# Storing three bfloat16 parts of q and k once, in place of three times, and setting the mask rows ahead of the first store

### Which function is being tuned?

```python
xn = _layernorm(x)
# attention, causal; S = 256, H = 16, d = 8
h = xn @ W1 + b1                                   # q, k, v of every head
w = einsum('bhqd,bhkd->bhqk', q, k) / sqrt(d)
w = softmax(w * mask - (1.0 - mask) * 1e6)
attn = einsum('bhqk,bhkd->bhqd', w, v) @ Wp + bp
# experts
scores = softmax(xt @ wg)
top_scores, sel = top_k(scores.T, 512)             # each expert picks its tokens
routed = xt[token_idx] * top_scores
h = silu(routed @ w1) * (routed @ w3)
out = zeros.at[token_idx].add(h @ w2)
return x + attn + out
```

### What does the change do?

Each part of q and k is stored once: one DMA for each part and batch in place of two with three copies each. A load of half a batch is six DMAs in place of two: for each part a q block, whose 8 channel rows are read three times by a repeating source, and a k block; a row is 8 heads x 256 tokens, 4 KB. The mask rows of both buffers are set by the same DMAs, all six ahead of the first store, in place of six for each buffer between the stores. VectorE fills the constants of the mask rows (18 memsets) at its start, in place of GpSimd. GpSimd's selects of the mask rows stand ahead of the reciprocal deviations of chunks 1 and 2, two of them ahead of chunk 0's. VectorE takes the statistics of chunks 2 and 3 and the first rest of batch 0 earlier.

```diff
-        qk_rows = nc.dram_tensor("qk_rows", (B, 2, PARTS * PARTS, P, S), BF16).ap()
+        qk_dram = nc.dram_tensor("qk_parts", (B, 2, PARTS, P, S), BF16).ap()
-            def store_part(n, i):
-
-                for t in range(2):
-                    rows = qk_rows[n, t].rearrange("(i j) r t -> i r j t", i=PARTS)[i] if t == 0 else \
-                        qk_rows[n, t].rearrange("(i j) r t -> j r i t", i=PARTS)[i]
-                    sp.dma_start(rows, qk_parts[:, n % 2, t, i, :].unsqueeze(1).broadcast_to([P, PARTS, S])
-                                 ).then_inc(parts_out[n % 2], 16)
...
                 sp.wait_ge((part0_up, part1_up, part2_up)[i], n + 1)
-                store_part(n, i)
+                sp.dma_start(qk_dram[n].rearrange("q i p t -> i p q t")[i],
+                             qk_parts[:, n % 2, :, i, :]).then_inc(parts_out[n % 2], 16)
...
-                sp.wait_ge(parts_out[n % 2], 32 * PARTS * (n // 2 + 1))
+                sp.wait_ge(parts_out[n % 2], 16 * PARTS * (n // 2 + 1))
                 heads = slice(8 * half, 8 * half + 8)
-                for t, aug in ((0, q_aug), (1, k_aug)):
-                    rows = qk_rows[n, t].rearrange("c (a d h) t -> a c d h t", a=2, d=D)[half]
-                    sp.dma_start(aug[0:KS, n % 2, heads], rows).then_inc(qk_in[n % 2][half], 16)
+                k = qk_dram[n, 1].rearrange("j (a d h) t -> a d j (h t)", a=2, d=D)[half]
+                for i in range(PARTS):
+                    rows = slice(i * PARTS * D, (i + 1) * PARTS * D)
+                    q = qk_dram[n, 0, i].rearrange("(a d h) t -> a d (h t)", a=2, d=D)[half]
+                    sp.dma_start(q_aug[rows, n % 2, heads].rearrange("p h t -> p (h t)"),
+                                 q.unsqueeze(1).broadcast_to([D, PARTS, 8 * S])).then_inc(qk_in[n % 2][half], 16)
+                    sp.dma_start(k_aug[rows, n % 2, heads].rearrange("p h t -> p (h t)"),
+                                 k).then_inc(qk_in[n % 2][half], 16)
...
-                    sp.dma_start(aug[at:at + count, slot],
-                                 rows[:, t, :].unsqueeze(1).broadcast_to([count, HEADS, S])).then_inc(mask_in[slot], 16)
+                    sp.dma_start(aug[at:at + count].rearrange("p b h t -> p (b h) t"),
+                                 rows[:, t, :].unsqueeze(1).broadcast_to([count, 2 * HEADS, S])).then_inc(mask_in, 16)
...
-            for i in range(PARTS):
-                set_mask(0, i)
-                store_qk(0, i)
-            load_qk(0, 0)
-            load_qk(0, 1)
-            for i in range(PARTS):
-                set_mask(1, i)
-                store_qk(1, i)
-            load_qk(1, 0)
-            load_qk(1, 1)
+            for i in range(3):
+                set_mask(i)
+            for n in range(2):
+                for i in range(PARTS):
+                    store_qk(n, i)
+                load_qk(n, 0)
+                load_qk(n, 1)
...
-            find_rstd(0)
-            find_rstd(1)
             pool.wait_ge(mask_set, 18)
...
-            find_rstd(2)
...
+            find_rstd(0)
...
+            find_rstd(1)
+            find_rstd(2)
             find_rstd(3)
...
+                    dve.memset(fine[:, t, :, i], value).then_inc(mask_set, 1)
+                    dve.memset(group[:, t, :, i, :], value).then_inc(mask_set, 1)
...
+            find_stats(2)
             normalize(1)
-            find_stats(2)
             take_first_k()
+            find_stats(3)
+            rest(0)
             normalize(2)
-            rest(0)
-            find_stats(3)
             last_part_first_batch()
```

More of the change, by code:

```diff
@@ L185, in attention_moe_block @@
         mask_rows_up = sem("mask_rows_up")
-        mask_in = [sem("mask_in0"), sem("mask_in1")]
+        mask_in = sem("mask_in")
         v_set = sem("v_set")
@@ L353, in load_qk, with set_mask @@
                                  zero16[:].unsqueeze(1).broadcast_to([PARTS, 8, S])).then_inc(qk_in[n % 2][half], 16)
-            def set_mask(slot, i):
+            def set_mask(i):
                 rows, at, count = ((fine_rows, KM, FINE), (group_rows, KM + FINE, GROUPS),
@@ L450, in _ @@
                                pattern=[[0, TILES], [1, NE]], channel_multiplier=-1).then_inc(consts_up, 1)
[L454 to L461, removed]
             def find_rstd(c):
@@ L573, in first_part @@
                 if n >= 2:
-                    act.wait_ge(parts_out[n % 2], 32 * PARTS * (n // 2))
+                    act.wait_ge(parts_out[n % 2], 16 * PARTS * (n // 2))
                 act.activation(qk_parts[:, n % 2, :, 0], qk_f[:, n % 2], ACT.Copy).then_inc(part0_up, 1)
@@ L697, in _ @@
         def _(dve):
+            fine = fine_rows[:].rearrange("p t (j r) -> p t j r", r=4)
+            group = group_rows[:].rearrange("p t (g j r) -> p t g j r", j=4, r=4)
+            for i in range(4):
+                for t, value in ((0, 2.0 ** (78 - 52 * i)), (1, -(2.0 ** (52 * i - 109)))):
+                    dve.memset(fine[:, t, :, i], value).then_inc(mask_set, 1)
+                    dve.memset(group[:, t, :, i, :], value).then_inc(mask_set, 1)
+            dve.memset(order_rows[:, 0, :], 1.0).then_inc(mask_set, 1)
+            dve.memset(order_rows[:, 1, :], -(2.0 ** 21)).then_inc(mask_set, 1)
             def find_stats(c):
@@ L1099, in nat_unit @@
                 ps = nat_ps[v % 2]
-                if n == 1 and v == 0:
-                    pe.wait_ge(mask_in[1], 96)
                 if v in (0, 6):
-                    pe.wait_ge(qk_in[p][q // 2], 32 * (n // 2 + 1) + 16 * (n // 2))
+                    pe.wait_ge(qk_in[p][q // 2], 96 * (n // 2 + 1) + 16 * (n // 2))
                 if n > 0 or v >= 2:
@@ L1245, in _ @@
             pe.wait_ge(k_set, 32)
-            pe.wait_ge(mask_in[0], 96)
+            pe.wait_ge(mask_in, 96)
             pe.wait_ge(wp_in, 32)
```

### What does the profiler show before the change?

The page is one execution under the profiler, slowest core; times in us unless marked ns, Lnnn a source line. Parts: engine busy times, 40 slices in busy tenths (PEclk is TensorE's granted clock), DMA queues, the critical chain, the costliest instruction groups (busy, mean ns, idle before and its releaser), DMA issues.

```text
span 277.0 us, 4965 instructions
## 1 busy us (share of the span) xinstructions
PE 193.9 (70%) x1801; PEld 135.5 (49%) x1801; DVE 176.1 (64%) x518; ACT 115.0 (42%) x222; POOL 112.8 (41%) x119
## 2 busy tenths in 40 slices
PE   0817356487368745879887896796988689878671
PEld 0616234364245524655644755465565555647441
DVE  4774987867964788666637772676576468455213
ACT  5322001442452553534524563344553455354650
POOL 8734400101110140514383485755848478452600
PEclk9977755555675785888979999599999999999997
DMA  6564874848977653414351537344546354130454
GB/s 187 118 143 111 201 181 133 266 136 234 302 212 205 174 167 95 107 38 113 69 127 31 147 50 175 44 84 113 89 128 101 68 143 72 20 33 1 43 152 151
DMA packets 47618, 34.39 MB, mean 124 GB/s; under 512 B 3338, under 2 KB 44778, under 8 KB 47594
## 3 DMA queue, kind: packets, MB, share of 16 engines
q1 hardware_dynamic: 41530, 29.55, 38.6%
q0 software_dynamic: 5632, 4.33, 12.1%
q10 hardware_dynamic: 432, 0.20, 0.3%
HBM read 17.31 MB, written 14.75 MB: 116 GB/s over the span
## 4 chain that ended last, share of the span: by engine, by line
PE 23%; issue 18%; POOL 11%; DVE 7%; ACT 4%; DMA 3%; DVEq 0%; POOLq 0%; ACTq 0%
POOL xg L521 5%; POOL expert_sum L533 5%; PE gate_ps L1190 4%; PE misc_ps L1200 4%; PE pv_ps L1153 3%; PE up_ps L1192 3%; DMA xg<-token_table,tok_index 2%; PE misc_ps L1210 2%; DVE row_m L824 1%; PE pv_ps L1157 1%; ACT probs L650 1%; DVE before L921 1%; DMA q_aug<-mT 1%; PE nat_ps L1114 1%; PE misc_ps L1180 1%
## 5 line engine op out<-in xcount | busy, mean ns | idle before, releaser
L824 DVE TENSOR_REDUCE row_m<-nat_ps 128x2 f32<-128x512 f32 (+1 forms) x96 | 64.6, 685 | 32.0 <-PE nat_ps L1116 24.3
L650 ACT ACTIVATE probs<-tr_ps 128x512 f32<-128x512 f32 x96 | 56.6, 595 | 51.5 <-PE tr_ps L1134 31.8
L533 POOL DMA_INDIRECT expert_sum<-y_sb,tok_index x32 | 52.6, 1644 | 48.6 <-ACT y_sb L621 41.3
L521 POOL DMA_INDIRECT xg<-token_table,tok_index x32 | 32.0, 999 | 24.7 <-DVE tok_index L927 15.9
L494 POOL TENSOR_TENSOR qk_parts_sb<-qk_rest,qk_parts_sb 128x512 bf16<-128x512 f32 x7 | 8.1, 1155 | 62.4 <-ACT qk_parts_sb L580 62.4
L954 DVE SCALAR_TENSOR_TENSOR silu<-tanh_g,gate_ps 128x512 f32<-128x512 f32 x16 | 11.0, 687 | 22.6 <-ACT tanh_g L665 22.6
L1132 PE MATMUL tr_ps<-q_aug,k_aug 123*128 123x128 bf16 x128 | 23.9, 239 | 1.6 <-DMA q_aug<-mT 1.4
L1114 PE MATMUL nat_ps<-k_aug,q_aug 72*128 72x128 bf16 x128 | 24.6, 244 | 0.5 <-DVE row_m L824 0.5
L1116 PE MATMUL nat_ps<-k_aug,q_aug 123*128 123x128 bf16 x128 | 24.8, 245 | 0.0
L1134 PE MATMUL tr_ps<-q_aug,k_aug 75*128 75x128 bf16 x128 | 24.1, 240 | 0.0
L1153 PE MATMUL pv_ps<-probs,v_aug 128*32 128x256 f32 x256 | 23.5, 444 | 0.2 <-ACT oT L658 0.2
(11 more groups left out here) (167 smaller groups left out, 375.1 us busy)
## 6 DMA issues: line engine op xcount, KB each, us to landing
qk_rows<-qk_parts_sb SPq DMA_DIRECT2D x48, 192.0 KB, 3.6
q_aug<-qk_rows SPq DMA_DIRECT2D x16, 288.0 KB
k_aug<-qk_rows SPq DMA_DIRECT2D x16, 288.0 KB
w_sb<-w SPq DMA_DIRECT2D x24, 128.0 KB, 2.4
token_table<-xn SPq DMA_DIRECT2D x4, 272.0 KB, 4.2
x_nat<-x SPq DMA_DIRECT2D x4, 256.0 KB, 3.7
expert_sum<-x_bias SPq DMA_DIRECT2D x4, 256.0 KB, 4.5
q_aug<-fine_rows SPq DMA_DIRECT2D x2, 256.0 KB
```

Of the source, the lines that this page charges most:

```text
L521: pool.indirect_dma_start(out=xg[:, e % 2, s, :], out_offset=None, in_=table[:, :], in_offset=bass.IndirectOffsetOnAxis(ap=tok_index[:, e, ...
L533: pool.indirect_dma_start(out=acc[:, :], out_offset=bass.IndirectOffsetOnAxis(ap=tok_index[:, e, s:s + 1], axis=0), in_=y_sb[:, e % 2, s, ...
L650: act.activation(probs[:, s % 6, :], tr_ps[s % 2][:], ACT.Exp).then_inc(exp_up, 1)
L824: dve.tensor_reduce(dst, nat_ps[v % 2][:].rearrange("p (h k) -> p h k", h=heads), AX_X, ALU.max).then_inc(nat_max, 1)
```

### What were the times without the change?

| | before |
|---|---|
| median of 3 runs | 276.4 us (275.66 to 279.04) |
| the profiled execution: time, span | 278.78 us, 277.0 us |
| TensorE, VectorE busy | 193.9 us (70%), 176.1 us (64%) |
| ScalarE, GpSimd busy | 115.0 us (42%), 112.8 us (41%) |
| mean granted TensorE clock | 0.839 |
| hardware DMA queue of SyncE (q1) | 41530 packets, 29.55 MB, 38.6% of 16 engines' span |
| under 2 KB, of 47618 DMA packets | 44778 |

### What did the forecast say?

It took two chains meeting at the first score matmul, loads and VectorE, to bound the start: 0.33 plus 1.6, about 1.9 us gained and carried on, perhaps another microsecond at the gathers. Forecast 273.5 us, range 269.5 to 277.2.

### Did it help?

Run time went up by 1.6%.

The kernel became slower: 283.36 us median of ten runs after the change, 279.63 us before, timed beside each other; the ratio is 1.0165 with a 95% interval of 1.0098 to 1.0232. (The ratio leaves out runs in which the chip was disturbed, so it is not the quotient of the two medians.) The profiled execution took 282.28 us, with a span of 280.5 us against 277.0 before, at a mean granted clock of 0.847 against 0.839.

A forecast was written before the change was run, and what follows sets the result against it.

The forecast's parts named there:

- the start: Up to the first score matmul: 0.33 us from the loads plus 1.6 us from VectorE's order, about 1.9 us gained.
- some 5 us of it: Start: shorter stores and 4 KB rows take batch 0's loads off the path, but only 0.33 us counts by itself.
- strongest way to the other side: Start: six mask DMAs queue before the first store; k landing at 32 us or later means about 277.5 us.
- VectorE's order: Start: earlier statistics remove the fourth chunk's 1.25 us wait for GpSimd's deviation, the rest runs back to back; 1.6 us estimated.
- The start is carried on: Until 93 us bit search and TensorE take turns, so an earlier start persists; six load issues have slack; no separate size.
- Lighter traffic for the gathers: At the gathers: lighter DMA traffic may give another microsecond.

### Why was the prediction wrong?

It forecast 273.5 us, with a range up to 277.2, from the 276.4 us then known for the kernel before: 1% faster. Ten runs each put the kernel before at 279.63 us and the changed one at 283.36, 1.65% slower (interval 1.0098 to 1.0232).

**The main cause.** The mask rows of both buffers stand in SyncE's one queue ahead of the first store of q and k. They are 1.5 MB; before, 0.5 MB stood ahead of the first store and another 0.25 MB between the stores. Issuing them takes SyncE until 21.6 us, with single DMAs of up to 2.89 us, though the first part was ready to be stored at 13.5 us; the loads, which wait for the stores, are issued at 29.88 us in place of 23.68, and VectorE's first row maximum starts at 37.0 us in place of 31.5. Moved alone into the kernel before, with its old stores and loads, the mask rows made it 3.8% slower (ratio 1.0379, interval 1.0283 to 1.0476). Put back alone in the changed kernel, so that the second buffer's rows follow batch 0's loads, they left a kernel 2.1% faster than before (0.9792, interval 0.9757 to 0.9827).

**The step that failed.** The prediction summed the start to 1.9 us gained; it was 5.5 us lost. The sum had no term for the mask rows, and it took the loads to be off the path altogether ("some 5 us of it"), from shorter stores and 4 KB rows. In the changed kernel the loads were the path: VectorE waited 9.00 us for scores that waited for k. The loads' rows had been 4 KB already (2,816 packets of 2 to 8 KB in both profiles), and from the first issue to use the loads take 6.5 us, about as long as the 7.2 us before; issuing six DMAs is 4.1 us of it, issuing two was 1.65 us. The stores did get shorter (by the median 2.1 us from issue to landing in place of 3.6 us), and at the start that was lost in the queue behind the mask rows.

**The term that was named and mis-sized.** The mask rows ahead of the first store were the prediction's strongest way to the other side, with k landing "at 32 us or later" and 277.5 us as the price. That condition was met, but the price was worked out for 32 us, and the first score matmul used k at 36.4 us. What counts is not that six DMAs stand in front but the time of their data. Rows of 32 partitions moved at about 180 GB/s, rows of 8 partitions at about 50, with half of the DMA engines' time in use. With the 8-partition rows joined into rows of 16 partitions the rate was 100 GB/s, the first row maximum started at 31.9 us, and the kernel was faster than before (0.9916, interval 0.986 to 0.9972), with all mask rows still in front. The rates could have been read in the trace of the kernel before, where half of the rows lay behind the first stores. Its DMA rate in 40 slices from 8 to 30 us:

```profile
GB/s 57 26 26 24 70 215 196 158 163 161 240 254 233 76 64 64 209 46 222 235 113 70 72 210 39 214 249 88 0 0 0 67 67 209 186 156 191 230 213 202
```

The slices of 158 to 215 (10.8 to 12.9 us) are the first fine rows; those of 64 to 76 (15.2 to 16.8 us) and of 70 and 72 (19.6 to 20.7 us) are group and order rows of 8 partitions.

**VectorE's order.** The prediction took VectorE to be busy until 31.21 us with the shifted logits (the gate's logits less their row maximum) and gave the new order 1.6 us. The direction was right and the size half: the shifted logits end at 28.03 us, 3.2 us earlier. But VectorE was not busy with them, it was held. In all six traces they end 0.15 or 0.16 us behind GpSimd's sum of x and the bias (`x_bias`), wherever they start. In the kernel before that sum is

```profile
26.56 4.50 POOL L510 TENSOR_TENSOR x_bias<-x_nat,bp_sb 128x2048 f32<-128x2048 f32 x1
```

and ends at 31.06 us; the shifted logits, which start at 28.43 us, take 2.78 us. With the mask rows put back by buffer they start just before its end, and take 0.38 us:

```profile
23.84 4.49 POOL L494 TENSOR_TENSOR x_bias<-x_nat,bp_sb 128x2048 f32<-128x2048 f32 x1
...
28.10 0.38 DVE L770 TENSOR_TENSOR shifted<-logits,row_max 128x128 f32<-128x128 f32 x1
```

So what moved VectorE's end is that GpSimd's sum starts 3.2 us earlier in the changed kernel (23.38 us). It stands behind the last part of batch 1, whose rest VectorE takes 3.0 us earlier (19.96 in place of 22.94 us): 2.0 us because the fourth chunk's normalizing starts at 15.98 us in place of 17.97, and 1.0 us because TensorE ran the projections in between at its higher clock level (granted 1.00 from 18 to 22 us) in place of its lower (0.50). In the changed kernel all this goes into the wait of 9.00 us; with the mask rows put back by buffer the row maximum starts at 28.9 us, and the gain is there.

**The start is carried on.** That held. The 5.5 us became 6.6 us at the end of the bit search (99.4 against 92.8 us) and 6.7 us at the first expert's token index (117.1 against 110.4); where the 1.2 us more come from was not followed.

**Lighter traffic for the gathers.** The prediction gave it a microsecond, without a working; the changed kernel makes up 3.2 us behind the token index, 2.0 of it until the first expert's output and 1.2 from there to the end. All three kernels traced with the new stores and loads need 22.2 to 22.4 us from token index to first output, both with the old ones 24.1 and 24.4 us. Timeline of the kernel before, the first expert's gathered rows and its first gate matmuls:

```profile
119.93 0.69 DVE L936 TENSOR_TENSOR xg_scaled<-xg 128x512 f32<-128x512 f32 x1 [1.25 <-DMA xg<-token_table,tok_index]
...
123.89 2.07 PE L1190 MATMUL gate_ps<-xgT,w_sb 128*128 128x512 f32 x2
```

The same rows of the kernel after:

```profile
125.86 0.69 DVE L932 TENSOR_TENSOR xg_scaled<-xg 128x512 f32<-128x512 f32 x1 [0.38 <-DMA xg<-token_table,tok_index]
...
129.69 1.12 PE L1184 MATMUL gate_ps<-xgT,w_sb 128*128 128x512 f32 x2 [0.23 <-ACT xgT L605]
```

VectorE waits 0.38 us for the gather in place of 1.25, and the matmuls behind it take 1.12 us in place of 2.07, which is TensorE at its higher level of clock (granted 1.00 from 129 to 131 us) and at its lower one (0.50 from 123 to 125 us in the kernel before). The same two matmuls take 1.12 and 1.13 us in the other two kernels with the new stores and loads, and 2.07 us in the kernel before with the mask rows moved. Windows of 35 us from the first output on, before and then after (the granted clock is the third number from the end):

```profile
134.80:169.80 35.00, 28.82 (x272) 19.96 (x270) 21.21 (x44) 15.64 (x31) 21.26 (x16) 0.95 0.48 100
```

```profile
139.50:174.50 35.00, 28.82 (x299) 20.10 (x297) 21.90 (x45) 16.51 (x32) 22.01 (x17) 1.00 0.47 106
```

The clock is 1.00 there in place of 0.95; from the first output to the end it is 0.96 in place of 0.95. That the lighter stores or the split loads bring the gather in sooner, and that the sooner gather keeps the clock up, is what these rows suggest; it was not tried by itself, and stores and loads were not told apart.

So the balance of the two profiled executions is: 5.5 us lost at the start, 1.2 more until the token index, 3.2 won back behind it, 3.5 us in all (280.5 against 277.0 us).

### What carries over to other kernels?

When transfers move ahead of others in one queue, count the time of their data at the rate that the trace shows for their own shape, not the number of issues; rows of few partitions may go at a fraction of the usual rate. Ask of everything that is put first who stands behind it: here rows that batch 1 needs at step 3 held up the stores that batch 0 needs at once. And before a gain is put down to larger rows, read the packet sizes: they tell what a transfer is really cut into. And before an engine is called busy, compare its operation with one of the same shape elsewhere in the trace: here one of 128 x 128 took 2.78 us where another took 0.29 us, because something held it.

### What did the runs show of the hardware?

- Mask rows of 512 B between partitions of one core moved, in windows of 2 us, at 179 to 205 GB/s with 32 partitions, 99 to 101 GB/s with 16 and 48 to 60 GB/s with 8: about in proportion to the partitions.
- A mask DMA's issue on SyncE's queue took 0.7 us with little in front of it (0.68 us for the first fine rows of the kernel before) and up to 2.9 us behind the slow mask rows, so that the issuing engine itself was held.
- Loads whose pattern names rows of 256 bfloat16 numbers (512 B), eight of which lie side by side at both ends, went in packets of 2 to 8 KB: the kernel with them has 2,816 such packets, and so has the one whose loads name the eight as one row.
- VectorE's subtraction of two SBUF tensors (128 x 128, float32) ended 0.15 or 0.16 us behind a GpSimd addition of two SBUF tensors that ran beside it, in all six traces: it took 2.78 to 3.00 us where it started 2.6 to 2.8 us before the addition's end, and 0.38 to 0.39 us where it started 0.2 us before.
